# A graph layer's start: x^T on a second DMA queue, the weight product by column halves, the first y tile ahead of the second

## The chip, the cores and the metric

The kernel runs on one core of one Trainium2 chip. The metric is the device time of one execution in microseconds (us), lower is better. Before the change the median of three runs is 457.34 us (457.03 to 457.54). A profiled execution, from which all rows come, took 457.24 us, of which 455.5 us lie between its first and its last instruction (the span).

## The reference

For each of eight batches, x is 1024 rows of 256 numbers; adj is a 1024 by 1024 mask of zeros and ones, the same for all batches.

```python
q = einsum('bnd,ed->bne', x, Wq)
k = einsum('bnd,ed->bne', x, Wk)
v = einsum('bnd,ed->bne', x, Wv)
rel = adj.T[None] * einsum('bnd,bmd->bnm', q, k)
rel = rel / norm(rel, axis=2, keepdims=True)
out = layernorm(x + einsum('bnm,bmd->bnd', rel, v))
```

## The kernel before, in words

The work is cut into 16 units, one for each half (512 rows n) of a batch. The kernel computes `G = Wq^T Wk` once, so that the scores of a unit are `x G^T x^T` style products: first a y tile pair (`y = G^T x^T`, two tiles of 128 x 512), then eight score tiles, each masked by adj, squared for the norm, and multiplied by x again (`zt`), and at the end by Wv (`fin`). To keep float32 accuracy with the faster fp32r matmuls, each operand is split in a high part (`_hi`, written by ScalarE or VectorE as a rounded copy) and a low part (`_lo`, the rest, written by VectorE or GpSimd), and each product is three matmuls: hi by hi, hi by lo, lo by hi. G itself is computed in full float32, which TensorE runs as two passes for each matmul.

Each engine has its own list of instructions, written out by hand, and engines wait for each other by semaphores. Nothing is reordered by a scheduler. The change touches only the start of the program, up to the y tiles of unit 0:

- **Loads.** SyncE (queue SP) issues the two row halves of the weights, `wqk_sb`, piece e = 0 and e = 1 (256 KB each, semaphores `wqk_in[e]`, line 255), then four pieces of x^T of batch 0 (256 KB each, line 258). Piece i = 2c + d holds column half c (the rows n of unit c) and feature half d. Pieces 0 and 1 belong to unit 0. Piece 0 sets `xt0_in[0]`, piece 1 `raw_in[0]`, piece 2 `xt0_in[1]`, piece 3 `raw_in[1]`. SP then waits for piece 1 before it issues the 512 KB loads of adj and x.
- **TensorE.** Four small warming matmuls on zeros (`keep_warm`), then eight matmuls for G (each 128 x 128, summed over e; G's column half c goes to bank `fin[c]`, in two products per e), then `first_y` (twelve products into `ring[0]` and `ring[1]`), then `project_y(1, 1, e)` for unit 1 (twelve more), then the score tiles. All are recorded at line 312, since one helper issues every matmul.
- **ScalarE.** `to_hi` (line 542) writes `g_hi` of both halves, then `xt_hi` pieces 1, 2, 3, then `fold`, then the four `y_hi`. Piece 1 also waits until piece 0 is done (`xt_hi_done`).
- **VectorE.** A copy writes `xt_hi` piece 0 (line 839); then `g_lo` half 0, `xt_lo` piece 0, `g_lo` half 1, `xt_lo` piece 2 (line 825).
- **GpSimd.** `xt_lo` of pieces 1 and 3 (line 816).

In `first_y`, a product `part(e, d, g, xx)` adds column half e of G by feature half d of x^T into y tile e. It needs `g_hi` or `g_lo` of half e, and piece d of `xt_hi` or `xt_lo`. The first one, `part(0, 0, g_hi, xh)`, waits for `g_hi_done` 1 and `xt_hi_done` 1.

Of the kernel before, what the change touches and what calls it, by code (L numbers as in the profile page):

```python
# [13 lines left out]
P = 128  # L14
KT = D // P
MT = N // P
HALF = N // 2
# [23 lines left out]
def at(u, n):  # L41
    return isinstance(u, int) and u == n


def before(u, n):
    return isinstance(u, int) and u < n
# [26 lines left out]
def run_units(eng, first, unit, last):  # L73
    first(0, 0)
    for u in range(1, PEEL):
        unit(u, u)
    with eng.Fori(0, TRIPS) as i:
        for s in range(BODY):
            unit(i * BODY + (PEEL + s), (PEEL + s) % BODY)
    unit(UNITS - 2, (UNITS - 2) % BODY)  # L80
    last(LAST, LAST % BODY)


def build(nc, x, xT, adj, wqk, wvT, out):
    ctx = ExitStack()
    with ctx:  # L86
        def sb(name, shape, dt=F32):
            return ctx.enter_context(nc.sbuf_tensor(name, shape, dt))
# [4 lines left out]
        def sem(name):  # L93
            return ctx.enter_context(nc.semaphore(name))
# [3 lines left out]
        xt_hi = [sb(f"xt_hi{i}", [P, KT, N], F32R) for i in range(2)]  # L98
# [15 lines left out]
        g_hi = sb("g_hi", [P, KT, D], F32R)  # L114
# [26 lines left out]
        wqk_in = [sem(f"wqk_in{e}") for e in range(KT)]  # L141
        wv_in = sem("wv_in")
        adj_in = [sem(f"adj_in{m}") for m in range(MT)]
        raw_in = [sem(f"raw_in{i}") for i in range(2)]
        xt0_in = [sem(f"xt0_in{i}") for i in range(2)]
# [3 lines left out]
        g_done = sem("g_done")  # L149
        g_hi_done = sem("g_hi_done")  # L150
# [7 lines left out]
        zeros_done = sem("zeros_done")  # L158

        xt_hi_done = sem("xt_hi_done")  # L160
# [38 lines left out]
        def unit_rows(t, u):  # L199
            return t[bass.ds(u * HALF, HALF), :].rearrange("(p t) d -> p t d", p=P)  # L200
# [3 lines left out]
        xT_rows = xT.rearrange("b c p k n -> (b c p) (k n)")  # L204

        def xt_piece(t, i):
            return t[:, i % KT, (i // KT) * HALF:(i // KT + 1) * HALF]
# [4 lines left out]
        def raw_xt(i):  # L212
            return raw[i // KT][:, (i % KT) * HALF:(i % KT + 1) * HALF]
# [17 lines left out]
        norm_out = fin[1][:, 0:2 * COLS]  # L231
        scaled = sq[0][:, 0:D]

        block = ctx.enter_context(nc.Block())

        @block.sync
        def _(sp):
            def load_xt(c, r0):
                sp.dma_start(raw[c][:, :], xT_rows[bass.ds(r0 + c * P, P), :]).then_inc(raw_in[c], 16)

            def load_xn(c, u):
                sp.dma_start(raw[c][:, :].rearrange("p (t d) -> p t d", t=NT), unit_rows(x_rows, u)
                             ).then_inc(raw_in[c], 16)

            def load_x(u, k):
                sp.dma_start(xo[k % 2][:, :, :], unit_rows(x_rows, u)).then_inc(x_in[k % 2], 16)

            def store(u, k):
                sp.dma_start(unit_rows(out_rows, u), xo[k % 2][:, :, :]).then_inc(stored[k % 2], 16)

            def load_adj(m):
                sp.dma_start(adj_sb[:, m, :], adj[m, :, :]).then_inc(adj_in[m], 16)

            for e in range(KT):
                sp.dma_start(wqk_sb[:, e, :, :], wqk[:, e, :, :]).then_inc(wqk_in[e], 16)  # L255
            for c in range(2):
                for d in range(KT):
                    sp.dma_start(raw_xt(2 * c + d), xT_rows[c * P:(c + 1) * P, d * HALF:(d + 1) * HALF]
                                 ).then_inc(raw_in[c] if d else xt0_in[c], 16)

            sp.wait_ge(raw_in[0], 16)
            load_adj(0)
            load_x(0, 0)
            load_adj(1)
            load_adj(2)
            load_x(1, 1)
            load_adj(3)
            sp.dma_start(wv_raw[:, :, :], wvT[:, :, :]).then_inc(wv_in, 16)
            for m in range(4, MT):
                load_adj(m)  # L270

            def next_xt(u, c):

                if at(u, 0):
                    sp.wait_ge(xt0_lo_done[2 * c], 1)
                    sp.wait_ge(xt0_lo_done[2 * c + 1], 1)
                    load_xt(c, 2 * P)
                elif not at(u, UNITS - 2):
                    sp.wait_ge(xn_lo_done, u * 2 + (2 * c + 2))
                    load_xt(c, u * P + 2 * P)  # L280

            def next_xn(u, c):
                if not at(u, LAST):
                    sp.wait_ge(xt_lo_done, u * 2 + 2 * c)
                    load_xn(c, u + (1 + c))

            def unit(u, k):
                (next_xn if k % 2 else next_xt)(u, 0)
                if not before(u, 2):
                    sp.wait_ge(normalised, u * NT - NT)  # L290
                    store(u - 2, k)
                    if k % 2 == 0:
                        sp.wait_ge(stored[0], u * 8)
                    else:
                        sp.wait_ge(stored[1], u * 8 - 8)
                    load_x(u, k)
                (next_xn if k % 2 else next_xt)(u, 1)

            run_units(sp, unit, unit, unit)
            sp.wait_ge(normalised, (UNITS - 1) * NT)  # L300
            store(UNITS - 2, 0)
            for n in range(NT - 1):
                sp.wait_ge(normalised, LAST * NT + n + 1)
                sp.dma_start(unit_rows(out_rows, LAST)[:, n, :], xo[1][:, n, :]).then_inc(stored[1], 16)
            sp.wait_ge(stored[0], 16 * B)
            sp.wait_ge(stored[1], 16 * (B - 1) + 16 * NT)

        @block.tensor
        def _(pe):
# [8 lines left out]

            pe.wait_ge(zeros_done, 1)
            keep_warm(WARM)  # L320
            for e in range(KT):
                pe.wait_ge(wqk_in[e], 16)
                for c in range(2):
                    for dt in range(KT):

                        last = mm(g_bank(c)[:, dt, :], wqk_sb[:, e, 0, dt * P:(dt + 1) * P],
                                  wqk_sb[:, e, 1, c * P:(c + 1) * P], e == 0 and dt == 0, e == KT - 1, True)
                    if e == KT - 1:
                        last.then_inc(g_done, 1)

            def wait_bank(order):

# [3 lines left out]
            def first_y():  # L336

                def part(e, d, g, xx, start=False, stop=False):
                    return mm(ring[y_bank(0, 0, e)][:, :], g[:, d, e * P:(e + 1) * P], xx[:, d, 0:HALF], start, stop)

                xh, xl = xt_hi[0], xt_lo[0]
                pe.wait_ge(g_hi_done, 1)
                pe.wait_ge(xt_hi_done, 1)
                part(0, 0, g_hi, xh, start=True)
                pe.wait_ge(g_lo_done, 1)
                part(0, 0, g_lo, xh)
                pe.wait_ge(g_hi_done, 2)
                part(1, 0, g_hi, xh, start=True)
                pe.wait_ge(xt_hi_done, 2)
                part(0, 1, g_hi, xh)  # L350
                part(0, 1, g_lo, xh)
                part(1, 1, g_hi, xh)
                pe.wait_ge(xt0_lo_done[0], 1)
                part(0, 0, g_hi, xl)
                part(1, 0, g_hi, xl)
                pe.wait_ge(g_lo_done, 2)
                part(1, 0, g_lo, xh)
                part(1, 1, g_lo, xh)
                pe.wait_ge(xt0_lo_done[1], 1)
                part(0, 1, g_hi, xl, stop=True).then_inc(tile_full, 1)  # L360
                part(1, 1, g_hi, xl, stop=True).then_inc(tile_full, 1)
# [178 lines left out]
        def _(act):  # L540
            def to_hi(dst, src):
                return nc.scalar.activation(dst, src, ACT.Copy)  # L542

            for c in range(2):
                act.wait_ge(g_done, c + 1)
                to_hi(g_half(g_hi, c), g_bank(c)).then_inc(g_hi_done, 1)

            for i in range(1, 2 * KT):
                if i == 1:
                    act.wait_ge(xt_hi_done, 1)  # L550
                act.wait_ge(raw_in[i // KT] if i % KT else xt0_in[i // KT], 16)
                to_hi(xt_piece(xt_hi[0], i), raw_xt(i)).then_inc(xt_hi_done, 1)
            act.wait_ge(fold_steps, 2 * QB)
            to_hi(fold[:, :], fold_raw).then_inc(fold_done, 1)

# [267 lines left out]
        def _(dve):  # L823
# [6 lines left out]
            def g_split(c):  # L830
                dve.wait_ge(g_hi_done, c + 1)
                to_lo(g_half(g_lo, c), g_bank(c), g_half(g_hi, c)).then_inc(g_lo_done, 1)

            def xt0_split(i):
                dve.wait_ge(xt_hi_done, i + 1)
                to_lo(xt_piece(xt_lo[0], i), raw_xt(i), xt_piece(xt_hi[0], i)).then_inc(xt0_lo_done[i], 1)

            dve.wait_ge(xt0_in[0], 16)
            nc.vector.tensor_copy(xt_piece(xt_hi[0], 0), raw_xt(0)).then_inc(xt_hi_done, 1)  # L839
            g_split(0)  # L840
            xt0_split(0)
            g_split(1)
            xt0_split(2)
# [263 lines left out]
```

## Time and profile before

| | |
|---|---|
| median of three runs | 457.34 us (457.03 to 457.54) |
| profiled execution | 457.24 us |
| its span | 455.5 us |
| TensorE matmuls busy | 447.3 us (98% of the span) |
| VectorE / ScalarE / GpSimd busy | 290.7 / 238.2 / 259.1 us |
| first `first_y` product starts | 7.17 us |

A time in a row counts from the start of the span. A row of the timeline stands for a run of like instructions: its start, the time from the first one's start to the last one's end, and how many. "[0.34 <-DVE xt_hi L839]" says that the engine was idle for 0.34 us before, and whose instruction ended that.

### The profile page before, as it was taken

How to read it: one execution, taken by the hardware profiler on the slowest of the kernel's cores; microseconds unless marked ns; L12 is line 12 of the kernel's file. 1: busy time of each engine (PE TensorE's matmuls, PEld its weight loads, DVE VectorE, ACT ScalarE, POOL GpSimd, SP SyncE). 2: the span in 40 equal slices, each digit the busy share in tenths (PEclk: the TensorE clock that was granted, in tenths of full speed). 3: DMA queues.
4: the chain of work that ended last, by engine and by line, in shares of the span. 5: the costliest groups of instructions: out<-in, count | busy, mean ns of one | idle time of the engine just before them, and what ended most of it. 6: DMA issues, size and time to landing. Idle time of an engine off the chain costs nothing.

```text
span 455.5 us, 7331 instructions
## 1 busy us (share of the span) xinstructions
PE 447.3 (98%) x2200; PEld 379.3 (83%) x2200; DVE 290.7 (64%) x634; ACT 238.2 (52%) x452; POOL 259.1 (57%) x224
## 2 busy tenths in 40 slices
PE   8999999999999999999999999999999999999994
PEld 7888888888888888888888888888888888888994
DVE  3756666667666666657666576566656676665874
ACT  4745355564554645555465554654556464554643
POOL 5683556645565564755637465574646735564542
PEclk9999999999999999999999999999999999999999
DMA  7930103303042121311213121131302314020012
GB/s 237 412 112 1 48 1 128 104 2 138 3 145 85 47 92 47 138 46 53 85 46 138 46 92 46 63 122 46 128 10 92 98 40 138 1 87 7 22 71 93
DMA packets 11251, 37.72 MB, mean 83 GB/s; under 512 B 1248, under 2 KB 1760, under 8 KB 11232
## 3 DMA queue, kind: packets, MB, share of 16 engines
q1 hardware_dynamic: 11088, 37.36, 23.4%
q8 instruction: 9, 0.15, 0.1%
q10 hardware_dynamic: 144, 0.13, 0.1%
q14 instruction: 10, 0.08, 0.1%
HBM read 29.10 MB, written 8.39 MB: 82 GB/s over the span
## 4 chain that ended last, share of the span: by engine, by line
PE 97%; DMA 1%; DVE 0%; issue 0%; SPq 0%; POOLq 0%; POOL 0%; ACT 0%
PE ring L312 49%; PE zt L312 39%; PE fin L312 9%; DMA raw<-xT 1%; SPq L255 0%; POOLq L86 0%; POOL rstd L735 0%; ACT xo L694 0%; DVE xo L910 0%; DVE xt_hi L839 0%; DVE stats L920 0%; DVE meanvar L926 0%; DVE var_eps L930 0%; DVE shift L942 0%
## 5 line engine op out<-in xcount | busy, mean ns | idle before, releaser
L743 POOL TENSOR_TENSOR sqsum<-sqsum,sq 128x512 f32<-128x512 f32 x112 | 145.7, 1301 | 146.0 <-ACT sq L598 145.7
L542 ACT ACTIVATE rel_hi<-ring 128x512 fp32r<-128x512 f32 x128 | 76.8, 600 | 200.1 <-DVE ring L850 199.9
L825 DVE TENSOR_TENSOR rel_lo<-ring,rel_hi 128x512 fp32r<-128x512 f32 x128 | 88.5, 691 | 105.7 <-ACT sq L598 101.7
L312 PE MATMUL zt<-rel_hi,xn_hi 128*128 128x512 f32 (+1 forms) x272 | 103.9, 382 | 0.0
L312 PE MATMUL zt<-rel_hi,xn_lo 128*128 128x512 f32 (+1 forms) x272 | 102.6, 377 | 0.0
L312 PE MATMUL zt<-rel_lo,xn_hi 128*128 128x512 f32 (+1 forms) x272 | 102.6, 377 | 0.0
L850 DVE TENSOR_TENSOR ring<-ring,adj_sb 128x512 f32<-128x512 f32 x128 | 88.3, 690 | 20.1 <-PE ring L312 19.4
L312 PE MATMUL ring<-y_hi,xt_hi 128*128 128x512 f32 x256 | 100.0, 391 | 0.0
L312 PE MATMUL ring<-y_lo,xt_hi 128*128 128x512 f32 x256 | 100.0, 390 | 0.0
L312 PE MATMUL ring<-y_hi,xt_lo 128*128 128x512 f32 x256 | 99.6, 389 | 0.0
L598 ACT ACTIVATE sq<-ring 128x512 f32<-128x512 f32 x112 | 66.5, 594 | 0.0
L312 PEld LDWEIGHTS zt<-rel_hi,xn_hi 128*128 128x128 f32 x272 | 51.2, 188 | 9.7
L312 PEld LDWEIGHTS zt<-rel_hi,xn_lo 128*128 128x128 f32 x272 | 51.1, 188 | 9.5
L312 PEld LDWEIGHTS zt<-rel_lo,xn_hi 128*128 128x128 f32 x272 | 51.2, 188 | 9.0
L312 PEld LDWEIGHTS ring<-y_hi,xt_lo 128*128 128x128 f32 x256 | 48.1, 188 | 10.2
L312 PEld LDWEIGHTS ring<-y_hi,xt_hi 128*128 128x128 f32 x256 | 48.2, 188 | 9.1
L312 PEld LDWEIGHTS ring<-y_lo,xt_hi 128*128 128x128 f32 x256 | 48.2, 188 | 8.9
L312 PE MATMUL fin<-wv_hl,zt_hi 128*128 128x256 f32 x240 | 44.1, 281 | 0.0
L312 PEld LDWEIGHTS fin<-wv_hl,zt_hi 128*128 128x128 f32 x240 | 39.1, 190 | 2.4
L910 DVE SCALAR_TENSOR_TENSOR xo<-fin,rnorm,xo 128x256 f32<-128x256 f32 x60 | 26.9, 471 | 18.8 <-POOL rnorm L730 12.1
L758 POOL TENSOR_TENSOR xn_lo<-raw,xn_hi 128x512 fp32r<-128x512 f32 x28 | 36.3, 1296 | 0.0
L750 POOL TENSOR_TENSOR xt_lo<-raw,xt_hi 128x512 fp32r<-128x512 f32 x28 | 36.3, 1296 | 0.0
(66 smaller groups left out, 482.5 us busy)
## 6 DMA issues: line engine op xcount, KB each, us to landing
xo<-x SPq DMA_DIRECT2D x16, 512.0 KB, 3.3
out<-xo SPq DMA_DIRECT2D x15, 512.0 KB, 2.6
raw<-xT SPq DMA_DIRECT2D x14, 512.0 KB, 3.4
raw<-x SPq DMA_DIRECT2D x14, 512.0 KB, 3.3
adj_sb<-adj SPq DMA_DIRECT2D x8, 512.0 KB, 8.0
raw<-xT SPq DMA_DIRECT2D x4, 256.0 KB, 5.1
wqk_sb<-wqk SPq DMA_DIRECT2D x2, 256.0 KB, 2.8
out<-xo SPq DMA_DIRECT2D x3, 128.0 KB, 1.9
```

The source lines that it names most:

```text
L312: return nc.tensor.matmul(o, l, r, start=start, stop=stop, skip_group_check=shared)
L542: return nc.scalar.activation(dst, src, ACT.Copy)
L598: nc.scalar.activation(dst[:, :], ring[s_bank(u, k, j)][:, :], ACT.Square).then_inc(squared, 1)
L743: nc.gpsimd.tensor_tensor(sqsum[h][:, :], sqsum[h][:, :], sq[(ADDS * h + j - 1) % 2][:, :], ALU.add).then_inc(added, 1)
L750: nc.gpsimd.tensor_tensor(xt_piece(xt_lo[nb], i), raw_xt(i), xt_piece(xt_hi[nb], i).bitcast(F32), ALU.subtract).then_inc(xt_lo_done, 1)
L758: nc.gpsimd.tensor_tensor(xn_piece(xn_lo, i), raw_xn(u, i), xn_piece(xn_hi, i).bitcast(F32), ALU.subtract).then_inc(xn_lo_done, 1)
L825: return nc.vector.tensor_tensor(dst, src, hi.bitcast(F32), ALU.subtract)
L850: nc.vector.tensor_tensor(t, t, adj_sb[:, j, (k % 2) * HALF:(k % 2 + 1) * HALF], ALU.mult).then_inc(masked, 1)
L910: nc.vector.scalar_tensor_tensor(t, fin_of(w, n), rnorm[h][:, n:n + 1], t, ALU.mult, ALU.add).then_inc(x_added, 1)
```

## The change

The first two pieces of x^T (unit 0's) are issued from ScalarE's own DMA queue, as soon as VectorE's first memset is done, where they stood third and fourth on SP's queue. SP keeps pieces 2 and 3 behind the weights. TensorE computes G's column half 0 over both weight pieces before half 1. In `first_y` the products of y tile 0 that need no more than half 0 of G stand ahead of those of y tile 1. ScalarE splits G's half 0, then x^T piece 1, then G's half 1. VectorE writes `g_lo` of half 0 ahead of the copy of piece 0.

```diff
+        def load_xt0(queue, c, d):
+            queue.dma_start(raw_xt(2 * c + d), xT_rows[c * P:(c + 1) * P, d * HALF:(d + 1) * HALF]
+                            ).then_inc(raw_in[c] if d else xt0_in[c], 16)
...
             for e in range(KT):
                 sp.dma_start(wqk_sb[:, e, :, :], wqk[:, e, :, :]).then_inc(wqk_in[e], 16)
-            for c in range(2):
-                for d in range(KT):
-                    sp.dma_start(raw_xt(2 * c + d), xT_rows[c * P:(c + 1) * P, d * HALF:(d + 1) * HALF]
-                                 ).then_inc(raw_in[c] if d else xt0_in[c], 16)
+
+            for d in range(KT):
+                load_xt0(nc.sync, 1, d)
...
-            for e in range(KT):
-                pe.wait_ge(wqk_in[e], 16)
-                for c in range(2):
+            for c in range(2):
+                for e in range(KT):
+                    if c == 0:
+                        pe.wait_ge(wqk_in[e], 16)
                     for dt in range(KT):
                         last = mm(g_bank(c)[:, dt, :], wqk_sb[:, e, 0, dt * P:(dt + 1) * P],
                                   wqk_sb[:, e, 1, c * P:(c + 1) * P], e == 0 and dt == 0, e == KT - 1, True)
-                    if e == KT - 1:
-                        last.then_inc(g_done, 1)
+                last.then_inc(g_done, 1)
...
                 part(0, 0, g_hi, xh, start=True)
                 pe.wait_ge(g_lo_done, 1)
                 part(0, 0, g_lo, xh)
-                pe.wait_ge(g_hi_done, 2)
-                part(1, 0, g_hi, xh, start=True)
                 pe.wait_ge(xt_hi_done, 2)
                 part(0, 1, g_hi, xh)
                 part(0, 1, g_lo, xh)
-                part(1, 1, g_hi, xh)
                 pe.wait_ge(xt0_lo_done[0], 1)
                 part(0, 0, g_hi, xl)
+                pe.wait_ge(g_hi_done, 2)
+                part(1, 0, g_hi, xh, start=True)
+                part(1, 1, g_hi, xh)
                 part(1, 0, g_hi, xl)
                 pe.wait_ge(g_lo_done, 2)
                 part(1, 0, g_lo, xh)
...
-            for c in range(2):
+            act.wait_ge(zeros_done, 1)
+            for d in range(KT):
+                load_xt0(nc.scalar, 0, d)
+
+            def split_xt0(i):
+                act.wait_ge(raw_in[i // KT] if i % KT else xt0_in[i // KT], 16)
+                to_hi(xt_piece(xt_hi[0], i), raw_xt(i)).then_inc(xt_hi_done, 1)
+
+            def split_g(c):
                 act.wait_ge(g_done, c + 1)
                 to_hi(g_half(g_hi, c), g_bank(c)).then_inc(g_hi_done, 1)
-            for i in range(1, 2 * KT):
-                if i == 1:
-                    act.wait_ge(xt_hi_done, 1)
-                act.wait_ge(raw_in[i // KT] if i % KT else xt0_in[i // KT], 16)
-                to_hi(xt_piece(xt_hi[0], i), raw_xt(i)).then_inc(xt_hi_done, 1)
+            split_g(0)
+            act.wait_ge(xt_hi_done, 1)
+            split_xt0(1)
+            split_g(1)
+            split_xt0(2)
+            split_xt0(3)
...
+            g_split(0)
             dve.wait_ge(xt0_in[0], 16)
             nc.vector.tensor_copy(xt_piece(xt_hi[0], 0), raw_xt(0)).then_inc(xt_hi_done, 1)
-            g_split(0)
             xt0_split(0)
             g_split(1)
             xt0_split(2)
```

On TensorE, from the first matmul of G (operands `fin0`, `fin1` are G's column halves, `ring0` and `ring1` the two y tiles of unit 0), before:

```order
L312 MATMUL fin0<-wqk_sb 128x128 [waits wqk_in0]
L312 MATMUL fin0<-wqk_sb 128x128
L312 MATMUL fin1<-wqk_sb 128x128 x2
L312 MATMUL fin0<-wqk_sb 128x128 [waits wqk_in1]
L312 MATMUL fin0<-wqk_sb 128x128
L312 MATMUL fin1<-wqk_sb 128x128 x2
L312 MATMUL ring0<-xt_hi0,g_hi 128x512 [waits xt_hi_done,g_hi_done]
L312 MATMUL ring0<-xt_hi0,g_lo 128x512 [waits g_lo_done]
L312 MATMUL ring1<-xt_hi0,g_hi 128x512 [waits g_hi_done]
L312 MATMUL ring0<-xt_hi0,g_hi 128x512 [waits xt_hi_done]
```

and of the change:

```order
L315 MATMUL fin0<-wqk_sb 128x128 [waits wqk_in0]
L315 MATMUL fin0<-wqk_sb 128x128
L315 MATMUL fin0<-wqk_sb 128x128 [waits wqk_in1]
L315 MATMUL fin0<-wqk_sb 128x128
L315 MATMUL fin1<-wqk_sb 128x128 x4
L315 MATMUL ring0<-xt_hi0,g_hi 128x512 [waits xt_hi_done,g_hi_done]
L315 MATMUL ring0<-xt_hi0,g_lo 128x512 [waits g_lo_done]
L315 MATMUL ring0<-xt_hi0,g_hi 128x512 [waits xt_hi_done]
L315 MATMUL ring0<-xt_hi0,g_lo 128x512
L315 MATMUL ring0<-xt_lo0,g_hi 128x512 [waits xt0_lo_done0]
L315 MATMUL ring1<-xt_hi0,g_hi 128x512 [waits g_hi_done]
```

Half 0 of G is now complete after four matmuls in place of six, and the wait for the second weight piece stands after two matmuls in place of four. The third y product now needs piece 1 of x^T, where it needed half 1 of G.

On ScalarE, from its first instruction on, before:

```order
L542 ACT_TABLE_LOAD
L542 ACTIVATE g_hi<-fin0 128x2x128 [waits g_done]
L542 ACTIVATE g_hi<-fin1 128x2x128 [waits g_done]
L542 ACTIVATE xt_hi0<-raw0 128x512 [waits raw_in0,xt_hi_done]
L542 ACTIVATE xt_hi0<-raw1 128x512 [waits xt0_in1]
```

and of the change:

```order
L235 DMA raw0<-xT 128x512 [waits zeros_done]
L235 DMA raw0<-xT 128x512
L545 ACT_TABLE_LOAD
L545 ACTIVATE g_hi<-fin0 128x2x128 [waits g_done]
L545 ACTIVATE xt_hi0<-raw0 128x512 [waits raw_in0,xt_hi_done]
L545 ACTIVATE g_hi<-fin1 128x2x128 [waits g_done]
L545 ACTIVATE xt_hi0<-raw1 128x512 [waits xt0_in1]
```

The two DMA issues stand ahead of ScalarE's table load, and the split of piece 1 stands between the two halves of G.

On VectorE, behind its two memsets, before:

```order
L839 CAST xt_hi0<-raw0 128x512 [waits xt0_in0]
L825 TENSOR_TENSOR g_lo<-fin0,g_hi 128x2x128 [waits g_hi_done]
L825 TENSOR_TENSOR xt_lo0<-raw0,xt_hi0 128x512 [waits xt_hi_done]
L825 TENSOR_TENSOR g_lo<-fin1,g_hi 128x2x128 [waits g_hi_done]
L825 TENSOR_TENSOR xt_lo0<-raw1,xt_hi0 128x512 [waits xt_hi_done]
```

and of the change:

```order
L839 TENSOR_TENSOR g_lo<-fin0,g_hi 128x2x128 [waits g_hi_done]
L854 CAST xt_hi0<-raw0 128x512 [waits xt0_in0]
L839 TENSOR_TENSOR xt_lo0<-raw0,xt_hi0 128x512 [waits xt_hi_done]
L839 TENSOR_TENSOR g_lo<-fin1,g_hi 128x2x128 [waits g_hi_done]
L839 TENSOR_TENSOR xt_lo0<-raw1,xt_hi0 128x512 [waits xt_hi_done]
```

The copy of piece 0 now stands behind an instruction that waits for G's half 0.

## Rows read from the trace of the kernel before

**Rows 1.** The page: shares of the span in the chain that ended last, by engine.

```profile
PE 97%; DMA 1%; DVE 0%; issue 0%; SPq 0%; POOLq 0%; POOL 0%; ACT 0%
```

**Rows 2.** TensorE in one window: from:to, length, busy (matmuls), clock, DMA share, GB/s.

```profile
10.24:448.80 438.56, 438.56 (x2164) 1.00 0.23 80
```

**Rows 3.** The chain in order of time, its first 7 us.

```profile
0.81 0.38 SPq L255
...
1.24 0.43 SPq L255
...
1.71 4.86 DMA raw<-xT
```

**Rows 4.** Timeline: ScalarE's table load; TensorE's warming, G, and G's passes 7 and 8.

```profile
0.80 1.28 ACT L542 ACT_TABLE_LOAD   x1 [0.80 <-PEq L1087]
...
1.12 2.07 PE L312 MATMUL ring<-sq 128*128 128x128 f32 x8 [1.12 <-DVE own_sum L828]
3.54 3.29 PE L312 MATMUL fin<-wqk_sb 128*128 128x128 f32 x16 [0.34 <-DMA wqk_sb<-wqk]
...
4.98 0.63 PE L312 MATMUL fin<-wqk_sb 128*128 128x128 f32 x2
```

**Rows 5.** Tile wqk_sb: G's 16 passes (ns min/median/max), then the weights' landing times.

```profile
L312 PE MATMUL fin<-wqk_sb x16: 274/421/581, 3.5 to 6.5; 128*128 128x128 f32 x16
...
DMA to landing us min/median/max: 2.7/2.8/2.9
```

**Rows 6.** TensorE's windows during G: columns as in rows 2.

```profile
3.53:3.90 0.37, 0.36 (x1) 1.00 1.46 166
3.53:5.39 1.86, 1.85 (x8) 1.00 0.85 204
```

**Rows 7.** Timeline: ScalarE, VectorE and GpSimd around the first y products.

```profile
6.59 0.43 DVE L839 CAST xt_hi<-raw 128x512 fp32r<-128x512 f32 x1 [5.48 <-DMA raw<-xT]
...
6.86 0.38 ACT L542 ACTIVATE g_hi<-fin 128x256 fp32r<-128x256 f32 x1
...
6.94 0.42 DVE L825 TENSOR_TENSOR g_lo<-fin,g_hi 128x256 fp32r<-128x256 f32 x1
...
7.27 0.68 DVE L825 TENSOR_TENSOR xt_lo<-raw,xt_hi 128x512 fp32r<-128x512 f32 x1
...
7.34 0.64 ACT L542 ACTIVATE xt_hi<-raw 128x512 fp32r<-128x512 f32 x1
...
8.13 1.30 POOL L816 TENSOR_TENSOR xt_lo<-raw,xt_hi 128x512 fp32r<-128x512 f32 x1 [3.38 <-ACT xt_hi L542]
...
9.39 1.76 POOL L816 TENSOR_TENSOR xt_lo<-raw,xt_hi 128x512 fp32r<-128x512 f32 x1
```

**Rows 8.** Timeline: y products of unit 0 (8.03: weight load of the fourth), first of unit 1.

```profile
7.17 0.47 PE L312 MATMUL ring<-xt_hi,g_hi 128*128 128x512 f32 x1 [0.34 <-DVE xt_hi L839]
...
7.47 0.44 PE L312 MATMUL ring<-xt_hi,g_lo 128*128 128x512 f32 x1
...
8.03 0.19 PEld L312 LDWEIGHTS ring<-xt_hi,g_hi 128*128 128x128 f32 x1 [0.33 <-ACT xt_hi L542]
...
8.37 0.40 PE L312 MATMUL ring<-xt_hi,g_lo 128*128 128x512 f32 x1
...
10.24 0.40 PE L312 MATMUL ring<-xt_hi,g_hi 128*128 128x512 f32 x1
```

**Rows 9.** Windows of the first loads: length, clock, DMA share, GB/s.

```profile
1.50:2.00 0.50, 1.00 0.61 53
2.00:2.50 0.50, 1.00 0.60 180
2.50:3.50 1.00, 1.00 1.08 391
3.50:4.50 1.00, 1.00 0.87 156
```

**Rows 10.** Timeline: the only DMA on ScalarE's queue before, at the end.

```profile
452.72 0.38 ACTq L697 DMA_DIRECT2D out<-xo  x1
```

## The prediction, made before the change was run

> **What bounds the kernel now.** I read the page first: where the chain that ended last lies says which engine to follow. It is TensorE for 97% [rows 1]. The windows say how tight: from 10.24 us, where unit 1's first y product starts, to 448.80 us, TensorE is busy for 438.56 us of 438.56 [rows 2]. So whatever the change does must be settled by 10.24 us: each 0.1 us by which that product starts earlier or later moves the end by as much, as long as what follows stays fed. The chain in order of time shows what sets the start: SP issues the weights at 0.81 and 1.24 us, x^T piece 0 is issued at 1.71 and lands 4.86 us later, at 6.57, VectorE copies it, and the first y product starts at 7.17 [rows 3, 7, 8]. A timeline of the engines shows a second chain that is nearly as late. The weights land 2.7 to 2.9 us after their issue [rows 5], so piece 0 at 3.53 and piece 1 near 4.1. TensorE starts G at 3.54 and needs 3.29 us for its 16 passes [rows 4]. Its own clock shows in them: the page gives a granted clock of 1.00 from the start, yet the same pass takes 421 ns at the median and 274 at the least [rows 5]; one starts every 0.21 us at first (1.2 GHz) and every 0.11 us behind some 6.1 us (2.4 GHz). Half 0 of G is split when twelve passes are done. The two chains end within 0.2 us of each other, so loading x^T earlier alone would gain nearly nothing. The change attacks both.
>
> **The change, step by step.** The sum is made against the profiled execution, 457.24 us, which is 0.10 us under the median of the runs.
>
> *G half 0 after eight passes.* If the weights land as before, eight passes end at 4.98 + 0.63 = 5.61 us [rows 4]. It was twelve, near 6.39 (G's end at 6.83 less four passes of 0.11). The second weight piece is now wanted after four passes, 3.54 + 0.37 + 3 x 0.21 = 4.54 [rows 6], and lands near 4.1; its slack is 0.4 us.
>
> *The splits.* `g_hi` starts 0.03 us behind G (before: G ends at 6.83, the second `g_hi` starts at 6.86 [rows 4, 7]) and takes 0.38: 5.64 to 6.02. `g_lo` at 6.05. The copy of piece 0 now queues behind it, 0.33 us later as VectorE's next instruction was before (6.94 to 7.27 [rows 7]): 6.38. Product 1 follows 0.58 us behind the copy's start, as from 6.59 to 7.17 [rows 7, 8]: 6.96. It was 7.17. This new order is a new wait: behind `g_hi` now stand the copy of piece 0, and with it ScalarE's split of piece 1, then G's half 1 and pieces 2 and 3. Product 2 no longer waits for `g_lo`.
>
> *Product 3 wants piece 1.* The copy ends at 6.81, ScalarE starts piece 1 some 0.08 us later and takes 0.64 [rows 7], to 7.53. Product 3 starts 0.05 us behind, as before (7.34 + 0.64 = 7.98, weights loaded at 8.03 [rows 8]): 7.58. TensorE idles for some 0.15 us there. The step behind such a wait is 0.34 us (8.03 to 8.37), and then eight steps take 10.24 - 8.37 = 1.87 us, 0.234 each [rows 8]. Product 13, unit 1's first, comes ten steps behind product 3: 7.58 + 0.34 + 9 x 0.234 = 10.02. It was 10.24: a gain of 0.22 us.
>
> *What is late next.* `xt_lo` of piece 0 ends near 7.5 and is wanted by product 5 at 8.15. G's half 1 is split by ScalarE to 7.9, and wanted by product 6 at 8.39. GpSimd starts `xt_lo` of piece 1 0.15 us behind ScalarE, at 7.68; it took 1.30 and 1.76 us for such a one [rows 7], so it ends at 8.98 to 9.44, and product 11 wants it at 9.56. The next, for piece 3, then ends at 11.20 at the latest, where product 18 wants it at 11.19. So the slack is gone but little is lost, 0 to 0.06 us. I take a gain of 0.2.
>
> *ScalarE's queue.* Two issues of 0.38 us each, as the one at the end [rows 10], start at 1.12, where VectorE's first memset also frees TensorE [rows 4], and end near 1.9. The table load of 1.28 us [rows 4] goes behind them, to 3.2. ScalarE has nothing to do before 5.6, so this costs nothing; with G done earlier than 3.2 it would. SP is free of two issues and waits for piece 1 before adj as before.
>
> *What the second queue does to the weights.* The rows show no two queues at work at once, so this is bounded. Below nothing: while x^T's first packets moved, from 3.5 to 4.5 us, the engines carried only 156 GB/s, against 391 just before [rows 9]. If such a slow start leaves room for the other queue, the weights come as before, and piece 0, issued 0.6 us earlier and free of the weights ahead of it, lands by 5.5, well ahead of the copy at 6.38. Above: equal turns from piece 0's first packet on, worked out below, 1.01 us on half 0 of G. I take the lower end for the first weight piece, and a delay within its 0.4 us of slack for the second, as the traffic of the first microsecond (53 and 180 GB/s [rows 9]) is well under what the engines carry later, and so is that of x^T's own start. The Trainium skill, "DMA: Bandwidth & Descriptors", section "Issuing engines are not separate DMA queues", speaks against this: it says that DMAs from any engine run on the same 16 DMA engines and interleave, and that issuing from several saves only the issue time. By that rule the sum is that of the first rival, a loss in place of 0.2 us gained. This trace can't decide between them.
>
> So the forecast is 457.24 - 0.2 = 457.0 for an execution like the profiled one, and 457.1 for the median. 0.2% of this kernel is 0.9 us, about what a measurement can tell from no change, so this counts as no change.
>
> **The rivals.**
>
> *Equal turns: the weights come late.* Piece 0's first packets move near 2.1 us (issue at 1.12, and about 1.0 as on SP, issued at 0.81 and first seen between 1.5 and 2.0 [rows 3, 9]). Weight piece 0 has by then moved some 45 of its 262 KB (53 GB/s for 0.5 us, 180 for 0.1). Its other 217 KB take turns with as much of x^T, which at 391 GB/s adds 0.56 us: it lands at 4.1. The second piece adds another 262 KB, 0.67 us: 4.14 + 0.56 + 0.67 = 5.37. TensorE then waits behind four passes, and the other four end at 5.41 + 0.37 + 2 x 0.21 + 0.42 = 6.62, 1.01 later than 5.61. The loss is 1.01 - 0.22 = 0.79 us: 458.1 for the median. For: the DMA share is over 1 from 2.5 to 3.5 us [rows 9], so there is no free room then. Against: the thin first microsecond. The rule of the Trainium skill named above is this one.
>
> *The clock rises late, and the kernel is slower.* With the weights late, TensorE's gap between the warming matmuls and G, 0.34 us before [rows 4], grows to 0.9 and a second gap opens inside G. If the rise to 2.4 GHz, at 6.1 us before, then comes behind the first y products, each of them steps by some 0.45 us in place of 0.234 (estimate: by 0.21 to 0.11, as G's passes do). Six of them cost 1.3 us on top of the 0.79: 459.4. For: the rise followed 2.6 us of unbroken work. Against: gaps of 0.3 us did not prevent it. [...]
>
> *x^T comes no earlier.* If the slow start moves along with x^T, or all six loads share the engines so that piece 0 still lands near 6.57, the copy starts at 6.59 and product 1 at 7.17 as before; product 3 follows at 7.79 and product 13 at 10.23. No gain: 457.3.
>
> *An earlier clock.* If the rise falls at the start of G, its eight passes take 0.8 us less, and the gain is 1.0: 456.3. For: the rise's cause shows in no row, so it may shift either way. Against: G has the same passes at the same time.
>
> **How the numbers follow.** Forecast 0.47, x^T no earlier 0.17, equal turns 0.22 (of which 0.04 with stalls of x^T's first packets on top, beyond 458.2), late clock 0.10, early clock 0.04. Faster by over 0.2% is the early clock, 0.04; slower the late clock and the 0.04, 0.14; within is the rest, 0.82. The range takes in the forecast with the spread of the runs below it, 457.1 - 0.4, and equal turns, to 458.2; 0.18 is left out.
>
> **What would show it.** Right: weight pieces land by 3.8 and 4.5, `g_hi` starts near 5.65, the copy of piece 0 follows `g_lo` near 6.4, product 1 at 6.96, product 13 at 10.0, and from there 438.6 us without a gap. Equal turns: G starts at 4.1 or later and stops between the two weight pieces. x^T no earlier: VectorE idle between `g_lo` and the copy, released by a DMA. Late clock: first y products that step by over 0.4 us. It would be wrong altogether if TensorE showed gaps behind 10.24 us.

## The result, and the profile after

The changed kernel takes **458.58 us** (median of 7 runs, 458.12 to 458.82), the kernel before 457.08 us (7 runs, 456.77 to 457.54): a ratio of 1.0031 (95%: 1.0021 to 1.0040). It is slower by 1.5 us, more than the 0.2% that a measurement here can tell, and outside the range, which ended at 458.2. The profiled execution took 458.82 us with a span of 457.1, against 457.24 and 455.5.

The first thing to look at is again where TensorE's unbroken stretch begins. One window of TensorE in the changed kernel, with the columns of rows 2:

```profile
11.86:450.40 438.54, 438.54 (x2164) 1.00 0.22 78
```

It holds the same 2164 products in the same 438.5 us [rows 2], but starts at 11.86 us in place of 10.24: 1.62 us later, and the span is 1.6 us longer. So all of the loss lies ahead of unit 1's first product, and nothing behind it is concerned. The chain of the changed kernel, in order of time, shows what took x^T's place in it [rows 3]:

```profile
1.24 4.18 DMA wqk_sb<-wqk
...
5.46 2.93 PE fin L315 x12
8.39 3.63 PE ring L315 x12
```

Before, x^T piece 0 held up the first product. Now it is the second weight piece, which lands at 1.24 + 4.18 = 5.42 us and lets the last twelve passes of G start. It landed near 4.1 [rows 5]. The tile of the weights gives both pieces, as the least and the greatest time to landing, with G's passes (ns, least, median, greatest):

```profile
L315 PE MATMUL fin<-wqk_sb x16: 421/421/582, 4.1 to 8.0; 128*128 128x128 f32 x16
...
DMA to landing us min/median/max: 3.2/3.7/4.2
```

Issued at 0.81 and 1.24 us as before, the pieces take 3.2 and 4.2 us: they land at 4.05 and 5.42, where it was 2.7 to 2.9 [rows 5], 3.49 and 4.10. And no pass of G falls below 421 ns, where the last had come down to 274. The timeline, start and length, with the idle time ahead in brackets:

```profile
1.10 0.90 ACTq L235 DMA_DIRECT2D raw<-xT  x2
...
2.03 1.28 ACT L545 ACT_TABLE_LOAD   x1 [2.03 <-DVE own_sum L842]
...
6.72 0.38 ACT L545 ACTIVATE g_hi<-fin 128x256 fp32r<-128x256 f32 x1 [3.41 <-PE fin L315]
7.13 0.42 DVE L839 TENSOR_TENSOR g_lo<-fin,g_hi 128x256 fp32r<-128x256 f32 x1 [6.03 <-ACT g_hi L545]
...
7.48 0.42 DVE L854 CAST xt_hi<-raw 128x512 fp32r<-128x512 f32 x1
```

```profile
4.09 4.30 PE L315 MATMUL fin<-wqk_sb 128*128 128x128 f32 x16 [0.90 <-DMA wqk_sb<-wqk]
8.04 0.77 PE L315 MATMUL ring<-xt_hi,g_hi 128*128 128x512 f32 x1
8.62 0.63 PE L315 MATMUL ring<-xt_hi,g_lo 128*128 128x512 f32 x1
9.04 0.63 PE L315 MATMUL ring<-xt_hi,g_hi 128*128 128x512 f32 x1
9.47 0.63 PE L315 MATMUL ring<-xt_hi,g_lo 128*128 128x512 f32 x1
9.89 0.50 PE L315 MATMUL ring<-xt_lo,g_hi 128*128 128x512 f32 x1
10.23 0.63 PE L315 MATMUL ring<-xt_hi,g_hi 128*128 128x512 f32 x2
```

The reader is to see three things. x^T did come earlier: piece 0 landed at 4.76 us (6.57 before), and nobody waited for it. TensorE idles 0.90 us between warming and G (0.34 in rows 4), then again behind four passes. And the first five steps between products, from 8.04 to 10.23, take 2.19 us, 0.44 each, where the step from 10.23 on is about 0.24: the products run at 1.2 GHz until some 10.1 us, where the rise to 2.4 GHz came near 6.1 us before.

The loss splits at product 1. It starts 0.87 us later (8.04 against 7.17 [rows 8]). From it to product 13 there are 3.82 us against 3.07, another 0.75: five slow steps cost 2.19 - 5 x 0.234 = 1.02, less some 0.27 by which the first four steps of the kernel before were longer than 0.234 each (the fourth stood behind the wait for piece 1). Together 1.62 us.

### The profile page after: what moved, and what is told of

Its sections match the earlier page's. It is cut to its first block, busy times and chain, and to the rows that moved or that the text cites. A ratio compares the mean times of both kernels' runs of the same rounds, so it can differ in the third digit from the quotient of the medians.

```text
span 457.1 us, 7331 instructions
## 1 busy us (share of the span) xinstructions
PE 448.5 (98%) x2200; PEld 380.6 (83%) x2200; DVE 290.6 (64%) x634; ACT 237.8 (52%) x452; POOL 258.9 (57%) x224
## 4 chain that ended last, share of the span: by engine, by line
PE 97%; DMA 1%; DVE 0%; issue 0%; POOLq 0%; POOL 0%; ACT 0%; SPq 0%
PE ring L315 49%; PE zt L315 39%; PE fin L315 10%; DMA wqk_sb<-wqk 1%; POOLq L86 0%; POOL rstd L749 0%; ACT xo L708 0%; DVE xo L924 0%; SPq L259 0%; DVE stats L934 0%; DVE meanvar L940 0%; DVE var_eps L944 0%; DVE shift L956 0%
```

## The experiments

Each kernel ran in five rounds, 5 to 12 executions of it in all; medians stand against the kernel before in the same rounds. The ratio is not the quotient of the two medians, so the two can differ a little. Each trace is one execution: a time read from it need not be the kernel's usual one. In every profiled kernel where it was read, the span less the start of product 13 is 445.2 to 445.3 us (before 455.5 - 10.24, after 457.1 - 11.86), so that start is the second measure of each.

**The new orders without the second queue.** The changed kernel with all of x^T back on SP's queue:

```diff
-            for d in range(KT):
-                load_xt0(nc.sync, 1, d)
+            for c in range(2):
+                for d in range(KT):
+                    load_xt0(nc.sync, c, d)
...
-            act.wait_ge(zeros_done, 1)
-            for d in range(KT):
-                load_xt0(nc.scalar, 0, d)
```

> The new orders on TensorE, ScalarE and VectorE are kept, but all four pieces of x^T go back to SP's queue behind the weights. Theory (the second queue makes the weights late, TensorE gets gaps before and inside G, and its clock rises late): weights land at 3.5 and 4.1 us as before, G's half 0 ends near 5.6, the clock rises near 6.2, piece 0 of x^T still lands near 6.57 and sets product 1 at 7.2; product 13 near 10.2; time within 0.2 us of before. Rival (the new order costs the time: the copy behind g_lo, ScalarE's split of piece 1 between G's halves, product 3 waiting for piece 1): slower than before by 0.8 us or more.

456.96 us against 457.06; ratio 0.9996 (0.9987 to 1.0005): no change. TensorE's timeline:

```profile
3.47 3.07 PE L316 MATMUL fin<-wqk_sb 128*128 128x128 f32 x16 [0.27 <-DMA wqk_sb<-wqk]
6.90 0.47 PE L316 MATMUL ring<-xt_hi,g_hi 128*128 128x512 f32 x1 [0.36 <-DVE xt_hi L851]
...
8.07 0.50 PE L316 MATMUL ring<-xt_hi,g_hi 128*128 128x512 f32 x1 [0.47 <-ACT xt_hi L546]
...
10.46 0.39 PE L316 MATMUL ring<-xt_hi,g_hi 128*128 128x512 f32 x1
```

With the weights on time (3.43 and 4.06), product 1 starts earlier, at 6.90. Part of that is chance: x^T piece 0 landed at 5.80 us in this execution and at 6.57 in that of the kernel before, though nothing in its load differs. Then product 3 waits 0.47 us for piece 1, which lands at 7.30 as it stands fourth on SP's queue again, and the gain is spent. The orders alone are not the loss.

**The second queue without the new orders.** The kernel before with only the loads moved:

```diff
-            for c in range(2):
-                for d in range(KT):
-                    sp.dma_start(raw_xt(2 * c + d), xT_rows[c * P:(c + 1) * P, d * HALF:(d + 1) * HALF]
-                                 ).then_inc(raw_in[c] if d else xt0_in[c], 16)
+            for d in range(KT):
+                load_xt0(nc.sync, 1, d)
...
+            act.wait_ge(zeros_done, 1)
+            for d in range(KT):
+                load_xt0(nc.scalar, 0, d)
```

> Only x^T pieces 0 and 1 move to ScalarE's queue; all orders of G, of the products and of the splits stay as before. Theory: weights land near 4.05 and 5.4 us, TensorE stops between them, the clock rises near 10 us, half 0 of G is complete after twelve passes near 7.5, product 1 near 8.1, product 13 near 12; slower than before by 1.5 to 2.0 us, so the new order gives back 0 to 0.5 us of what the queue costs. Rival (order): within 0.3 us of before.

458.10 us, ratio 1.0020 (1.0011 to 1.0029): slower by 1.0 us on its own, less than the 1.5 to 2.0 expected. The weights land at 4.17 and 5.50.

```profile
4.21 3.78 PE L314 MATMUL fin<-wqk_sb 128*128 128x128 f32 x16 [1.02 <-DMA wqk_sb<-wqk]
7.65 0.77 PE L314 MATMUL ring<-xt_hi,g_hi 128*128 128x512 f32 x1
...
11.17 0.39 PE L314 MATMUL ring<-xt_hi,g_hi 128*128 128x512 f32 x1
```

The old order wants the second piece after eight passes, so there is no second gap; the one ahead of G is 1.02 us, and the clock rises near 8.8 us.

**The clock with the gap filled.** Warming stops before the late weights land; seven rounds of it in place of four close the gap. It was tried on the changed kernel and on the one with the queue alone:

```diff
-WARM = 4
+WARM = 7
```

> The changed kernel with seven warming matmuls in place of four, so that TensorE works without a stop from 1.12 us until weight piece 0 lands near 4.05. Theory: the weights are as late as in the changed kernel, but the clock rises near 6.2 again; product 1 near 7.8, product 13 near 10.9; about 1.0 us faster than the changed kernel, 0.5 to 0.7 us slower than before. Rival (the late weights alone cost the time, the clock is a bystander): as the changed kernel, 1.4 us slower than before.

> Only the queue is changed, as in the run of that name, with seven warming matmuls in place of four. Theory (the queue costs by late weights and a late clock, and G by column halves adds a second stop): weights at 4.05 and 5.4 us, the clock rises near 6 us, G goes through without a stop and ends near 7.0 us, product 1 near 7.2, product 13 near 10.3; 0.0 to 0.3 us slower than before, so the late clock was 0.7 to 1.0 of the queue's 1.0 us, and the new orders cost 0.3 to 0.5 us beside late weights. Rival (late weights alone): 1.0 us slower than before, as without the warming.

On the queue alone the loss is gone: 457.45 against 457.52, ratio 1.0001 (0.9992 to 1.0010), with weights still late (3.82 and 5.06 in the profiled execution).

```profile
1.12 3.36 PE L314 MATMUL ring<-sq 128*128 128x128 f32 x14 [1.12 <-DVE own_sum L834]
4.27 2.60 PE L314 MATMUL fin<-wqk_sb 128*128 128x128 f32 x16
6.90 0.49 PE L314 MATMUL ring<-xt_hi,g_hi 128*128 128x512 f32 x1
...
10.05 0.39 PE L314 MATMUL ring<-xt_hi,g_hi 128*128 128x512 f32 x1
```

G starts behind the warming without a gap, and takes 2.60 us in place of 3.78. On the changed kernel the ratio falls from 1.0031 to 1.0011 (1.0002 to 1.0020), 457.65 against 457.06; the two intervals don't meet. So some 0.9 us of each loss goes with the clock. What is left in the changed kernel is a wait for the copy of piece 0, which sits behind `g_lo`:

```profile
7.12 0.42 DVE L854 CAST xt_hi<-raw 128x512 fp32r<-128x512 f32 x1
...
7.68 0.47 PE L315 MATMUL ring<-xt_hi,g_hi 128*128 128x512 f32 x1 [0.46 <-DVE xt_hi L854]
...
10.66 0.39 PE L315 MATMUL ring<-xt_hi,g_hi 128*128 128x512 f32 x1
```

**More warming by itself.** The kernel before with five rounds, and the queue alone with six:

> The kernel before with five warming matmuls: TensorE has no gap ahead of G, which starts at about 3.6 us. If some executions of the kernel before have a late clock for its gap of 0.34 us, this takes them away: 0.1 to 0.3 us faster in the median and less spread. If 0.34 us never matters: within 0.1 us of before, or 0.1 slower for G's later start.

> The old orders, x^T pieces 0 and 1 on ScalarE's queue, six warming matmuls, which end near 3.9 us, about when weight piece 0 lands. With seven, G had to wait for them until 4.27 us. Theory (late weights cost nothing in the old orders once the clock is early): G starts near 4.0 and ends near 6.7, product 1 near 6.8, product 13 near 9.7; 0.1 to 0.4 us faster than before. If the clock rises late again, as with four: 1.0 us slower.

457.27 against 457.18, ratio 1.0002 (0.9993 to 1.0011), and 457.17, ratio 1.0000 (0.9992 to 1.0009). A fifth round gives the kernel before nothing, so more warming is worth nothing by itself, and what seven gave above fits the late clock taken back. In the profile with six rounds the first weight piece landed at 3.36, hardly late at all, and the second at 5.31: how late the first one comes differs between executions. Nor does any version tried beat the kernel before by what can be measured.

**The clock made late without late weights.** The kernel before with `WARM = 2`:

> The kernel before with two warming matmuls in place of four: nothing else changes, so the weights land at 3.5 and 4.1 us; TensorE's gap ahead of G grows from 0.34 to about 1.2 us. Theory: the clock rises late, at 9 to 10 us, G's last passes and the first six or so y products run at 1.2 GHz, slower than before by 1.0 to 1.5 us. Rival (clock a bystander): within 0.3 us of before.

457.45 against 457.06, ratio 1.0009 (1.0000 to 1.0018). The weights land as before; only the gap differs:

```profile
3.51 3.78 PE L312 MATMUL fin<-wqk_sb 128*128 128x128 f32 x16 [1.16 <-DMA wqk_sb<-wqk]
6.94 0.77 PE L312 MATMUL ring<-xt_hi,g_hi 128*128 128x512 f32 x1
...
10.47 0.39 PE L312 MATMUL ring<-xt_hi,g_hi 128*128 128x512 f32 x1
```

All of G runs slow, and the first products step by 0.57 and 0.45 us. The direction is as expected, the size is not: 0.4 us where 1.0 to 1.5 were expected, with an interval that reaches down to 1.0000. The slow G was done by 6.94, when product 1 started (7.17 in the kernel before; x^T piece 0 landed at 6.03 here, 6.57 there), so only the products' own steps cost: 3.53 us to product 13 against 3.07. In the changed kernel G itself is what is late.

**Which of the new orders costs, once the clock is early.** With seven rounds of warming, once with the copy of piece 0 back ahead of half 0's split, once with G by weight pieces:

```diff
-            g_split(0)
             dve.wait_ge(xt0_in[0], 16)
             nc.vector.tensor_copy(xt_piece(xt_hi[0], 0), raw_xt(0)).then_inc(xt_hi_done, 1)
+            g_split(0)
```

> The changed kernel with seven warming matmuls, and VectorE's copy of x^T piece 0 ahead of g_lo again. With an early clock the new orders beside the second queue still cost 0.6 us. Theory (the copy behind g_lo costs it: piece 0 lands near 4.7 us and lies unused until g_lo is written): the copy is done near 5.2, product 1 starts when G is through, near 7.25 in place of 7.68; about 0.4 us faster than with seven warming matmuls alone, 0.1 to 0.3 us slower than before. Rival (G by column halves costs it, since TensorE stops for the second weight piece): product 1 within 0.1 us of 7.68, 0.6 us slower than before.

```diff
-            for c in range(2):
-                for e in range(KT):
-                    if c == 0:
-                        pe.wait_ge(wqk_in[e], 16)
+            for e in range(KT):
+                pe.wait_ge(wqk_in[e], 16)
+                for c in range(2):
...
-                last.then_inc(g_done, 1)
+                    if e == KT - 1:
+                        last.then_inc(g_done, 1)
```

> The changed kernel with seven warming matmuls and G by weight pieces again; the copy of piece 0 stays behind g_lo. Theory (the copy's place costs the 0.6 us): G ends earlier but half 0 is complete only after twelve passes, so g_hi, g_lo and the copy come no earlier; product 1 near 7.7 to 8.0 us, TensorE idle ahead of it; 0.5 to 0.9 us slower than before. Rival (G by column halves costs it): product 1 near 7.1, within 0.2 us of before.

457.24 against 457.18, ratio 1.0008 (0.9998 to 1.0019), and 457.91, ratio 1.0016 (1.0007 to 1.0025). With the copy first:

```profile
4.83 0.43 DVE L853 CAST xt_hi<-raw 128x512 fp32r<-128x512 f32 x1 [3.73 <-DMA raw<-xT]
...
6.87 0.48 PE L315 MATMUL ring<-xt_hi,g_hi 128*128 128x512 f32 x1
...
9.81 0.39 PE L315 MATMUL ring<-xt_hi,g_hi 128*128 128x512 f32 x1
```

The copy runs as soon as the DMA lets it, product 1 follows G, and product 13 starts at 9.81 in place of 10.66. With G by weight pieces TensorE waits for the copy still longer:

```profile
8.39 0.47 PE L315 MATMUL ring<-xt_hi,g_hi 128*128 128x512 f32 x1 [0.77 <-DVE xt_hi L854]
```

So the copy's place is what the trace shows of the rest: 0.46 us of wait, 0.85 at product 13. The times do not establish it. The intervals of the three kernels overlap (1.0008, 1.0011 and 1.0016), and the two profiled executions lie 0.5 us below and 0.4 us above their own medians (456.76 and 458.35), which widens the difference that the traces show.

**The same edits with the late clock.** G by weight pieces in the changed kernel, the second edit above:

> The changed kernel, but G goes by weight pieces again (both column halves of piece 0, then both of piece 1); x^T stays on ScalarE's queue and the other orders stay changed. Theory (half by half asks for the late second weight piece after four passes in place of eight, so that TensorE stops once more inside G): no second gap, G's last pass ends near 8.0 in place of 8.4 us; 0.3 to 0.5 us faster than the changed kernel, 1.0 to 1.2 us slower than before. Rival (the half us between the changed kernel and the queue alone comes from the splits and the order of the y products): as the changed kernel, 1.4 to 1.6 us slower than before.

458.50 against 457.32, ratio 1.0033 (1.0021 to 1.0045), no better than the change: G ends earlier, at 7.80, and product 1, at 8.30, waits 0.50 us for the copy.

**How the second queue delays the weights.** Only piece 0 on ScalarE's queue; then the same behind a small ACTIVATE; then that with the copy first:

```diff
+            load_xt0(nc.sync, 0, 1)
...
-            for d in range(KT):
-                load_xt0(nc.scalar, 0, d)
+            load_xt0(nc.scalar, 0, 0)
```

> The changed kernel with piece 0 alone on ScalarE's queue; piece 1 goes back to SP's queue behind the weights. Theory (weights and x^T take equal turns): the first weight piece still lands near 4.05 us, the second near 4.75 in place of 5.42, one 256 KB piece's turn earlier (0.67 us); no gap inside G, G's last pass ends near 7.6 us or earlier; 0.5 to 1.0 us slower than before. Rival (ScalarE's queue delays the weights by something other than its bytes): second weight piece still near 5.4 us.

```diff
             act.wait_ge(zeros_done, 1)
+            to_hi(scratch[:, :], sq[0][:, 0:1])
             load_xt0(nc.scalar, 0, 0)
```

> As the kernel with piece 0 alone on ScalarE's queue, but a one-column dummy ACTIVATE ahead of the issue, so that the table load comes first and the issue falls at about 2.3 us. It computes one thing more, a copy of zeros that nobody reads. Theory: piece 0's first packets move at 3.3 us, behind the first weight piece, which lands at 3.5; the second lands by 4.5; G as in the kernel before without a gap, the clock rises near 6 us, half 0 of G done near 5.6, the copy behind g_lo at 6.4 if piece 0 has landed by then; product 1 near 7.0; 0.2 us faster to 0.2 us slower than before. Rival (any second queue delays the weights): weights later than 4 and 4.7 us and 0.5 us slower or more.

> As the one before, with VectorE's copy of piece 0 ahead of g_lo again. Theory: if piece 0 lands by 6.0 us, the copy is done before g_lo starts, product 1 starts when TensorE is through with G (near 6.8 us), piece 1 sets product 3; 0.3 to 0.6 us faster than before. If piece 0 lands near 6.5 as before, no gain. Rival (the copy behind g_lo costs nothing): same time as the one before.

458.63 us (ratio 1.0031, 1.0019 to 1.0043), 458.95 (1.0037, 1.0024 to 1.0050) and 458.77 (1.0034, 1.0021 to 1.0047), against 457.32. Half the bytes on the second queue delay the weights nearly as much as all: 3.96 and 5.24 in the first of them. Over the eleven kernels with x^T piece 0 on ScalarE's queue the traces have the first weight piece landing at 3.36 to 4.23 and the second at 5.06 to 5.50; in the four with only SP's loads (the kernel before, its two other warmings and the orders alone) they landed at 3.43 to 3.55 and 4.06 to 4.17. Equal turns by bytes wanted the second piece at 4.75, so that account of the delay fails. The second kernel missed its purpose, since the load did not come later:

```profile
0.80 1.28 ACT L547 ACT_TABLE_LOAD   x1 [0.80 <-PEq L1103]
1.11 0.42 ACTq L236 DMA_DIRECT2D raw<-xT  x1
2.10 0.20 ACT L547 ACTIVATE scratch<-sq 128x1 f32<-128x1 f32 x1
```

The third shows that while the clock is late the copy's place costs nothing that can be measured: it runs at 4.72, product 1 starts at 7.96 right behind G, and the time is that of the change.

**Other bytes on the second queue.** The kernel before with a spare load on ScalarE's queue at the time of x^T's in the change: 256 KB of the first weight piece again, or 64 KB, the first 512 bytes of each x^T row; the latter also on the kernel with the new orders alone:

```diff
+            act.wait_ge(zeros_done, 1)
+            nc.scalar.dma_start(xo[1][:, 0:2, :], wqk[:, 0, :, :]).then_inc(spare_in, 16)
```

```diff
+            nc.scalar.dma_start(xo[1][:, 0, 0:P], xT_rows[0:P, 0:P]).then_inc(spare_in, 16)
```

SP waits for the spare load before it fills that buffer with x.

> The kernel before, plus one load on ScalarE's queue at 1.1 us: 256 KB of weight piece 0 once more, into a buffer that is not in use yet. x^T stays on SP. It prices 256 KB on the second queue without x^T's own first packets. Theory A (the weights wait for the bytes of the other queue and, with x^T there, for x^T's slow first packets too): weight piece 0 lands at 3.9 to 4.1 us, piece 1 near 4.75 (4.10 and one piece's 0.65 us), not 5.3 as with x^T piece 0 on that queue. Theory B (a second queue in itself costs the weights 1.2 us): piece 1 near 5.3 us. In both x^T piece 0 lands near 7.2 us or later; 0.6 to 1.5 us slower than before.

> The kernel before, plus one load on ScalarE's queue at 1.1 us of the first 512 bytes of each of the 128 rows of x^T that pieces 0 and 1 come from (64 KB, a quarter of a piece), into a buffer not in use yet. If x^T's slow start is a cost of touching those rows for the first time, it falls beside the weights: weights at most 0.3 us late, the 3.5 to 4.5 us window moves well over 156 GB/s, piece 0 lands near 6.0 in place of 6.57; 0 to 0.3 us faster than before. If the slow start has another cause, piece 0 lands at 6.6 or later and the time is 0 to 0.5 us slower.

> As the one before, with the changed kernel's orders on TensorE, ScalarE and VectorE (all of x^T on SP). If the touch brings piece 0 by 6.3 and piece 1 by 6.9 us: product 1 near 6.9, product 3 near 7.5, product 13 near 10.0; 0.2 to 0.4 us faster than before. If not: as the orders alone, within 0.2 us of before, or as late as the touch makes the weights.

457.30 (ratio 1.0001, 0.9992 to 1.0010), 457.25 (1.0000, 0.9991 to 1.0009) and 457.48 (1.0003, 0.9994 to 1.0012), against 457.52: none costs or gives anything in the median, where 0.6 to 1.5 us of loss were expected of the first. The traces differ more. The windows from 2.5 to 4.5 us (clock, DMA share, GB/s at the end) of the changed kernel, then of the one with the spare weights:

```profile
2.50:3.50 1.00, 1.00 0.93 227
3.50:4.50 1.00, 1.00 0.99 363
```

```profile
2.50:3.50 1.00, 1.00 1.00 346
3.50:4.50 1.00, 1.00 0.77 281
```

With weight bytes on the second queue the engines move 346 GB/s in the first stretch, and the first weight piece is not delayed at all:

```profile
DMA to landing us min/median/max: 2.6/3.2/3.8
```

It lands at 3.46 us, the second at 5.01, late, but ahead of the ninth pass near 5.4, where the old order wants it. With x^T's bytes there they move 227 GB/s at nearly the same DMA share, where the kernel before had 391 [rows 9]. This looks as if the slow first packets of x^T had moved along with its load, on top of the weights, but no run shows that apart from the rest. What makes them slow stays open: having touched each row did not cure it (211 GB/s from 3.5 to 4.5 us, x^T piece 0 at 6.33).

The last kernel's profile is its slowest execution, 459.31 us. It shows that 64 KB on the second queue can go with a still later second piece, at 5.79, where the same 64 KB beside the old orders left it at 4.28. A piece of its chain, and a row of TensorE's timeline:

```profile
1.24 4.55 DMA wqk_sb<-wqk
5.83 2.93 PE L319 MATMUL fin<-wqk_sb 128*128 128x128 f32 x12 [1.15 <-DMA wqk_sb<-wqk]
```

So the delay does not go by the bytes, and by the median of 457.48 us it is not there in every execution of this kernel.

## Why the prediction was wrong

**The step that failed** is "What the second queue does to the weights": "I take the lower end for the first weight piece, and a delay within its 0.4 us of slack for the second". The pieces came 0.56 and 1.32 us later. The argument was that thin traffic in the first microsecond leaves room for another queue. But the row that the slow start of x^T was read from [rows 9] gave only its own traffic, 156 GB/s, at a DMA share of 0.87: a share that leaves little room, however few the bytes. In the changed kernel the stretch from 2.5 to 3.5 us, in which the weights move, had 227 GB/s at a share of 0.93, where it had been 391 GB/s. That the one caused the other is a reading, which no run isolates. The Trainium skill, "DMA: Bandwidth & Descriptors", section "Issuing engines are not separate DMA queues", has the loads of all issuers interleave on the same engines; the late weights agree with it (4.05 and 5.42 us).

**The second miss** is the clock, kept as a rival of its own with 0.10 beside 0.22 for the late weights. The two are one chain: late weights make the gap, and behind the gap the clock was late. The gap grew to 0.90 us, as "The clock rises late" wrote, and the rise came near 10.1 us. So the range should have run on to the sum of both. The Trainium skill, "TensorE: Matmul & The Clock Gate", section "What's actually happening", holds the slow clock to be the default, which activity lifts; the 421 ns of all 16 passes behind the gap agree. The price of a slow product was about right (steps of 0.58, 0.42, 0.43, 0.42 and 0.34 us, 0.44 in the mean, where 0.45 was given). The number of them was not: some four and a half in place of six, so 1.02 us, and 0.75 net of the 0.27 that the first steps had cost before, in place of 1.3.

**"Equal turns: the weights come late"** gave 4.1 and 5.37 for the pieces and 6.62 for the end of eight passes; measured 4.05, 5.42 and 6.68. Its numbers were right and its reason is not shown: half the bytes gave the same delay (5.24 where byte turns give 4.75), and other bytes of the same size none on the first piece. Its price of 0.79 us ended at half 0 of G; product 1 moved by 0.87.

**"G half 0 after eight passes"** and **"The splits"**: `g_hi` started 0.04 us behind pass eight and `g_lo` and the copy followed as given, 6.72, 7.13, 7.48, only a microsecond late. In the changed kernel the copy ended at 7.90 while TensorE still had G's last passes, and product 1 followed G at 8.04: the new wait had its price hidden by the slow clock. With the clock early it showed (0.46 us).

With the weights on time the chain held: in the orders alone the copy ran at 6.34 and product 1 at 6.90, where 6.38 and 6.96 were given.

**"Product 3 wants piece 1"** puts no price on when piece 1 lands. In the changed kernel it landed at 6.76, in time for the 6.89 of the sum. In the orders alone it came at 7.30 by SP's queue, and TensorE idled 0.47 us in place of 0.15; with seven or six rounds of warming it came by ScalarE's queue at 6.63 to 7.31. No run had the weights on time and x^T early at once, so whether the 0.2 us would have been gained stays open. The sum also starts from a late execution: piece 0's landing at 6.57, which set 7.17, is the latest of four traces with the same loads (5.80, 6.03 and 6.37 in the others).

**"ScalarE's queue"** held: two issues from 1.10 to 2.00, the table load to 3.31, ScalarE idle until 6.72. **"What is late next"** was not put to the test, since the waits ahead covered it. TensorE without a gap behind unit 1's first product held, and carried the whole account.

**In sum**: of 1.5 us, about 0.9 goes with the clock made late by the late weights (1.0031 to 1.0011 with the gap filled; 1.0020 to 1.0001 without the new orders). The remaining 0.6 is put down to the late weights together with the new orders, which want the second piece after four passes and put the copy behind `g_lo`; this part is argued from the traces, as 1.0011 (from 1.0002) and 1.0001 (to 1.0010) overlap. Late weights in the old orders cost nothing once the clock is early, as G then takes 2.60 us where it took 3.29 [rows 4], and the new orders with weights on time cost nothing.

**Open**: why x^T's first packets are slow, why a second queue holds up the weights, and what exactly sets the moment at which the clock rises. The rise came near 5.4 to 6.2 us in the profiled executions of the kernel before (gap ahead of G of 0.34 us), the new orders alone (0.27) and four filled ones. It came near 8.3 to 10.9 behind gaps of 0.80 to 1.16 ahead of G or inside it, but near 7.1 to 7.7 in four others with a gap of 0.3 or none, one of them the kernel before with five rounds. So the gap doesn't tell it alone.

## What to carry to other kernels

A load moved to an idle queue can delay the transfers already under way: before moving it, ask which of those the first work waits for, and what a delay of a microsecond does there. A gap on TensorE in the first microseconds can be paid twice, as the wait and as a later clock, so a load that may delay the first weights wants its warming stretched to their landing. Where two chains end close together, the one that the trace shows second is worth as much care as the one on the path.

## What was unexpected

A DMA issue on ScalarE's queue ran at 1.11 us although the program has an ACTIVATE ahead of it, which ran at 2.10, and a table load from 0.80 to 2.08: neither held back the issue. An extra 256 KB on the second queue at the start cost the kernel before nothing (1.0001), where 256 KB of x^T moved there cost 0.31%, though beside the new orders, which want the second weight piece sooner. And the profile's granted clock reads 1.00 in all of these windows, while the same pass takes 421 or 274 ns: at the start of a kernel the level is read from the passes.
